# Count matrix of a graph layer: who loads the step counts of finished bank pairs

**Trace summary.** How to read it: one execution, slowest core, us unless ns; L and a number is a source line. 1 busy time by engine, 2 the same in 40 slices (tenths; PEclk the granted TensorE clock), 3 DMA queues, 4 the chain that set the end, 5 groups by cost and what they waited for, 6 DMA issues and landing times.

```text
span 4135.6 us, 87200 instructions
## 1 busy us (share of the span) xinstructions
PE 3140.4 (76%) x21401; PEld 2106.9 (51%) x21402; DVE 3042.6 (74%) x10761; ACT 1263.4 (31%) x1961; POOL 1707.2 (41%) x1758
## 2 busy tenths in 40 slices
PE   5986888788888888888888863756666666599993
PEld 3754655565555556565665543234444444355551
DVE  2568887777778777777777766899999999633335
ACT  3640111111111111111111110349898888400005
POOL 3015777777777777777777744000000000000000
PEclk9997988888888887878778875669999999899996
DMA  5342333333333333333333320002222222445431
GB/s 146 124 166 80 114 111 112 111 113 111 112 112 111 112 112 112 112 111 111 111 112 112 112 65 20 0 16 116 109 116 109 116 115 110 183 207 218 191 137 31
DMA packets 169391, 465.50 MB, mean 113 GB/s; under 512 B 57047, under 2 KB 90323, under 8 KB 167074
## 3 DMA queue, kind: packets, MB, share of 16 engines
q0 software_dynamic: 82336, 223.26, 18.7%
q1 hardware_dynamic: 80734, 236.21, 14.9%
q10 hardware_dynamic: 6116, 4.21, 0.5%
HBM read 335.87 MB, written 130.13 MB: 113 GB/s over the span
## 4 chain that ended last, share of the span: by engine, by line
POOL 32%; PE 25%; DVE 22%; issue 14%; ACT 2%; DMA 2%; DVEq 2%; ACTq 1%; SPq 1%; POOLq 0%
POOL arena L627 32%; PE psum L1266 11%; DVE arena L1943 10%; PE psum L1251 3%; DVE work L1939 3%; PE psum L986 2%; PE psum L1054 1%; PE psum L990 1%; PE psum L1102 1%; DVEq L389 1%; ACT work L695 1%; DVE work L1608 1%; PE psum L1204 1%; PE psum L998 1%; DVE acc L1633 1%
## 5 line engine op out<-in xcount | busy, mean ns | idle before, releaser
L627 POOL DMA_INDIRECT arena<-kvtab,work x1664 | 1592.6, 957 | 736.0 <-issue 505.1
L695 ACT ACTIVATE work<-psum 128x784 f16<-128x784 f32 (+4 forms) x986 | 709.0, 734 | 523.0 <-PE psum L1043 331.3
L1054 PE MATMUL psum<-Qsplit,work 128*128 x5028 | 684.5, 253 | 143.7 <-DVE work L1648 81.0
L1102 PE MATMUL psum<-work 128*128 128x136 f32 x3360 | 718.9, 348 | 38.1 <-DVE acc L1633 21.7
L1251 PE MATMUL psum<-arena,work 128*128 128x392 f16 x2400 | 514.0, 347 | 276.4 <-DVE arena L1943 178.9
L1054 PEld LDWEIGHTS psum<-Qsplit,work 128*128 128x128 bf16 x5028 | 499.5, 100 | 334.9 <-issue 199.1
L1102 PEld LDWEIGHTS psum<-work 128*128 128x128 f32 x3360 | 552.7, 231 | 146.2 <-DVE acc L1633 111.9
L1943 DVE TENSOR_SCALAR arena<-arena,keyslot 128x392 f16<-128x392 f16 x2400 | 581.1, 317 | 0.0
L1251 PEld LDWEIGHTS psum<-arena,work 128*128 128x128 f16 x2400 | 319.5, 144 | 471.0 <-issue 452.9
L1633 DVE TENSOR_TENSOR acc<-psum,acc 128x136 f32 x1680 | 487.6, 290 | 92.3 <-PE psum L1102 55.7
L1648 DVE TENSOR_TENSOR work<-arena,psum 128x512 f32<-128x512 f32 x416 | 275.1, 681 | 343.6 <-DMA arena<-kvtab,work 324.0
(11 more groups left out here) (340 smaller groups left out, 2446.3 us busy)
## 6 DMA issues: line engine op xcount, KB each, us to landing
adj_d<-work SPq DMA_DIRECT2D x112, 784.0 KB, 3.3
work<-adj_d SPq DMA_DIRECT2D x8, 5488.0 KB, 16.1
arena<-adj_d SPq DMA_DIRECT2D x8, 5488.0 KB, 15.6
arena<-kvtab,work POOLq DMA_INDIRECT x1664
kvtab<-work SPq DMA_DIRECT2D x49, 512.0 KB, 2.6
list_d<-work SPq DMA_DIRECT2D x420, 4.5 KB
work<-reset_d SPq DMA_DIRECT2D x104, 64.0 KB
work<-rec_d SPq DMA_DIRECT2D x105, 56.0 KB
```

What stands on the lines that cost most here:

```text
L627: return pool.indirect_dma_start(to, None, table, bass.IndirectOffsetOnAxis(ap=idx, axis=0))
L695: return act.activation(to, of, ACT.Copy, **kw)
L1054: last = mm(bank[Q_BANK[q]][:, j * P:(j + 1) * P], hotT[:, t * P:(t + 1) * P], Qsplit[:, bass.ds(regs[t] * (3 * P) + part * P, P)], start= ...
L1102: mm(bank[5 + t % RING // 2][:, t % 2 * 256:t % 2 * 256 + SUMW], hot_step((u + 1) % 2, t), rows3[:, t, 0:SUMW], start=True, stop=True).the ...
```

**Timings so far.**

| what | before |
|---|---|
| time, median of 3 runs | 4132.47 us (4131.91 to 4139.54) |
| the profiled execution, its span | 4137.38 us, 4135.6 us |
| steps of the count matrix, TensorE (L1251) | 2,400, from 2770.4 to 3553.7 us of the span |
| VectorE one-hots of the steps (L1943) | 2,400, 581.1 us busy |
| VectorE one-hots, eight steps each (L1939) | 300, 206.2 us busy |
| TensorE busy, VectorE busy, ScalarE busy, from 2870 to 3070 us | 130.90, 192.17, 179.89 us |
| first product with the finished counts (L1266) starts | 3584.11 us |

**Task.**

```python
def _L1_gnn_ref(x, edge_index, eps, W1, b1, g1, be1, W2, b2, g2, be2):
    src, dst = (edge_index[0], edge_index[1])
    agg = jax.ops.segment_sum(x[src], dst, num_segments=N)
    h = (1.0 + eps) * x + agg
    h = jax.nn.relu(_batchnorm(h @ W1 + b1, g1, be1))
    h = jax.nn.relu(_batchnorm(h @ W2 + b2, g2, be2))
    return h + x
```

**Patch.** ScalarE loads eight step counts at the head of each of its 56 rounds and waits for `pair_summed` at the loaded count. SP no longer loads counts or increments `windows_done`; its loop holds the stores alone.

```diff
@@ sync (SP) @@
-            def signal_pairs(steps):
-                for n in steps:
-                    sp.wait_ge(sem("pair_summed"), n)
-                    sp.sem_inc(sem("windows_done"), 1)
-
             def store_windows(i, u):
                 sp.wait_ge(sem("windows_taken"), 4 * i + 8)
                 sp.dma_start(adj_d[:, bass.ds(i * (STRIDE * WC), STRIDE * WC)], adj_stage[u]).then_inc(sem(f"adj_stored{u}"), 16)
 
             for u in range(2):
                 sp.sem_inc(sem(f"adj_stored{u}"), 1)
-            signal_pairs(load_counts(SP_, finished_i[:, 0:4], 1, ARING + ASTEPS))
-            with sp.Fori(0, NV // (2 * STRIDE) - 1) as i:
-                steps = load_counts(SP_, finished_i[:, bass.ds(i * 8 + 4, 8)], 1, ARING + ASTEPS)
+            with sp.Fori(0, NV // (2 * STRIDE)) as i:
                 for u in range(2):
-                    signal_pairs(steps[4 * u:4 * u + 1])
                     store_windows(2 * i + u, u)
-                    signal_pairs(steps[4 * u + 1:4 * u + 4])
-            steps = load_counts(SP_, finished_i[:, NV // 2 - 4:NV // 2], 1, ARING + ASTEPS)
-            signal_pairs(steps[0:1])
-            store_windows(NV // STRIDE - 2, 0)
-            signal_pairs(steps[1:4])
-            store_windows(NV // STRIDE - 1, 1)
@@ scalar (ScalarE) @@
             for j in range(4):
                 zero_banks(j)
+            act.wait_ge(sem("plan_moved"), 176)
             with act.Fori(0, NV // (2 * STRIDE)) as i:
+                steps = load_counts(mybir.EngineType.Activation, finished_i[:, bass.ds(i * 8, 8)], 1, ARING + ASTEPS)
                 for u in range(2):
                     act.wait_ge(sem(f"adj_stored{u}"), 16 * i + 1)
                     for j in range(4):
-                        act.wait_ge(sem("windows_done"), (2 * i + u) * 4 + j + 1)
+                        act.wait_ge(sem("pair_summed"), steps[4 * u + j])
                         copy(adj_stage[u][:, 2 * j * WC:(2 * j + 2) * WC].rearrange("p (w c) -> p w c", c=WC),
                              two_banks(j)).then_inc(sem("windows_copied"), 1)
                         act.wait_ge(sem("windows_copied"), (2 * i + u) * 4 + j + 1)
                         zero_banks(j)
```

More of the change, by code:

```diff
@@ L401, in _ @@
         def _(sp):
-            SP_ = mybir.EngineType.SP
             sp.wait_ge(sem("tails_set"), 1)
```

**Outcome.** Slower: a run takes 1.2% more time than it did.

The changed kernel took 4183.88 us (median of 4 runs, 4175.36 to 4190.95), beside 4132.19 us for the kernel before (4 runs). The ratio of the runs is 1.0116, with a 95% interval of 1.0103 to 1.0129; 1.16% of 4132 us is 48 us, while the two medians lie 51.7 us apart.

A forecast was written before the change was run, and what follows sets the result against it. ScalarE was to become the slowest engine in the count matrix, in place of VectorE: 717 + 104 = 821 us against 787, plus 5 us of waits, moving the stage end about 39 us, to 4171 us, range 4138 to 4222.

The forecast's parts named there:

- VectorE sets the pace before, so shorter waits of ScalarE give nothing: Count matrix: VectorE, making one-hot tiles, waited only 18.3 us for TensorE; removing SP's hop removes some of ScalarE's 70.2 us waits.
- ScalarE can't hide the block, because each zeroing waits for its own copy: ScalarE's round: the 2.6 us load block starts only behind the fourth pair's zeroing; 1.85 us idle each, 56 times, 104 us.
- The old waits are absorbed almost wholly: ScalarE in the count matrix: finished pairs pile up while it loads, so perhaps 5 us of irregular waiting stays.
- The sum: ScalarE in the count matrix: 717 + 104 = 821 us against 787; stage end moves about 34 + 5 = 39 us.
- The strongest way to the other side: Count matrix: loads overlap activations, VectorE keeps the pace, a 2.6 us end block and part of the start go; 4127 us.

**Why the prediction was right, and where its sum was small.**

**The main cause.** The kernel went from 4132.19 to 4183.88 us because of one block of work: ScalarE's load of eight counts with its bound checks leaves 2.08 us of extra idle time at each turn from one of its 56 rounds to the next (2.85 us from zeroing to next copy, against 0.77 within a round; 2.83 to 2.86 at all 55 turns), which makes ScalarE slower than VectorE, the engine that set the pace. Adding only this load block to the kernel before, with SP's loads and its relay of finished pairs kept, gave a ratio of 1.0121; the change gave 1.0116. Leaving the change as it is and moving seven of the eight checks behind copies gave 1.0004 (0.9994 to 1.0014). So the exposed block is the loss, and the direct wait for TensorE is neither loss nor gain.

**VectorE sets the pace before, so shorter waits of ScalarE give nothing: right.** The prediction had VectorE as the slowest engine before, so that removing some of the 70.2 us that ScalarE waited for SP would not shorten the count matrix. With the checks spread behind the copies and SP's relay gone, VectorE was busy 192.56 us of 200 as before (192.17), ScalarE took 791.7 us from its first copy to its last zeroing, against 791.8, and the count matrix took 813.7 us against 813.6.

**ScalarE can't hide the block, because each zeroing waits for its own copy: right; the size was off.** The prediction put 1.85 us a round, 104 us in all. It took the block's length from SP's queue, rounded to 2.6 us (its rows give 2.66, and 1.90 us a round), and let it begin with the zeroing. In the trace the block is nearly as long, 2.53 us from the load to the copy (2791.92 to 2794.45), but it began 0.32 us after the zeroing, behind the turn of the loop, a piece of queue work that the zeroing had covered before. The exposed time was 2.08 us a turn, 114 us over the 55 turns inside ScalarE's span of the stage.

**The old waits are absorbed almost wholly: right.** From its first copy to its last zeroing ScalarE took 791.8 us before (2772.75 to 3564.59) and 838.7 us after (2764.18 to 3602.84). Of the 838.7 us, 717 are activations (448 pairs x 1.60 us), 114 the blocks, and 7.5 remain as other waits, where 5 had been forecast; before, 75 remained. So 114 us were added, 67 came out of waits, and 47 reached the end. Doing the block twice confirms that almost nothing more was there to absorb: the second block occupied the queue for 2.94 us a turn, 162 us over 55 turns, and the count matrix took 161.9 us longer.

**The sum.** The forecast was 39 us and 4171 us; the stage grew by 47 us, and the medians by 51.7 us to 4183.88 us. In the stage the blocks came to 114 us instead of 104 and the other waits to 7.5 instead of 5. Against that, ScalarE's time before was 791.8 us and not the 787 that the forecast took off (its activations and the waits named for SP alone), so a part of the two errors was balanced by luck: 10 + 2.5 - 5 is the missing 8 us, within rounding. The other 4.7 us, between the stage and the medians, are within what the executions differ by among themselves (4175.36 to 4190.95 us); by the ratio of 1.0116 the loss is 48 us.

**The strongest way to the other side** was that the loads overlap the activations. They do so only for the first half microsecond of the block; with the checks spread by hand behind the copies the exposed time at a turn fell from 2.08 to 0.51 us, and even then the time only returned to that of the kernel before, not to the 5 us less that this case had given it.

**TensorE's clock followed, it didn't lead.** Its granted clock from 2870 to 3070 us was 0.93 of the 2.4 GHz level, a mean of its two levels, with TensorE waiting longer for free banks (203.8 us in the stage, 89.6 before); in the kernel before and with the checks spread it was 0.99. Since ScalarE had only 7.5 us of waits left in the stage, there was no time for the lower clock to take. With the block done twice the clock fell to 0.79, and the longer turns still account for all of the added time.

**What to carry to other kernels.**

Before a wait is moved to the engine that it releases, price what comes with it: a load of counts and its bound checks is work of the engine's queue, which the busy share doesn't show, and here, on an engine that had 75 us of 792 to spare, 114 us of it cost time. Add it to the engine's own cycle and compare the sum with the engine that sets the pace; what exceeds the old idle time is the loss. If the work must move, put its pieces behind the issue of long instructions, where the queue would stand still anyway: here that took the ratio from 1.0116 to 1.0004.

**What the runs showed that was not expected.**

- A register load of eight counts took 0.55 us on ScalarE's queue behind the turn of the loop, but 1.13 us when it stood directly behind a block of eight checks; the cause is open.
- A gap that the queue's own work fills is named after whichever semaphore came last: the same 2.0 us were put down to TensorE in the changed kernel, and in the kernel before with the load block added to SP or, in 19 gaps, to no releaser at all ("issue").
- TensorE's granted clock in the stage went down to 0.79 with the block done twice, in a window where it was busy nearly as long as in the changed kernel (122.77 and 123.83 us of 200) but with fewer products (485 and 576):

```profile
2870.00:3070.00 200.00, 122.77 (x485) 69.81 (x482) 152.74 (x556) 141.00 (x179) 0.00 (x0) 0.79 0.22 88
```
